# Two samples' attention buffers laid out apart, and the weight splits and the samples' steps put in a written-out order

**Profile.** One profiled execution on the slowest core, in us unless ns is written; L12 is line 12 of the kernel. 1 busy time (PEld: TensorE's weight loads), 2 busy tenths in 40 slices (PEclk: granted clock), 3 DMA queues, 4 the chain that ended last, 5 costly groups with the idle time before them and its releaser, 6 DMA issues. The chain is left out here.

```text
span 396.1 us, 7650 instructions; the slowest of 8 cores (393.0 to 396.1 us)
## 1 busy us (share of the span) xinstructions
PE 247.6 (63%) x3052; PEld 184.9 (47%) x3052; DVE 225.7 (57%) x498; ACT 147.3 (37%) x276; POOL 165.9 (42%) x183
## 2 busy tenths in 40 slices
PE   0225987599877585868498416921208998786770
PEld 0112445246656463646155304521207887676760
DVE  2476547545716625575409656378575957785630
ACT  1016340345444014121525404643415675553540
POOL 6610404180833200511405073265542557777633
PEclk9999995599989868555558855675557999998995
DMA  8968200023232000130202131322541332333321
GB/s 189 221 136 198 78 3 16 7 61 81 60 86 62 2 2 2 41 102 1 80 2 60 40 102 40 99 76 65 149 124 41 50 53 43 48 48 46 48 24 20
DMA packets 21603, 25.79 MB, mean 65 GB/s; under 512 B 4268, under 2 KB 16816, under 8 KB 21568
## 3 DMA queue, kind: packets, MB, share of 16 engines
q1 hardware_dynamic: 18112, 21.18, 20.3%
q0 software_dynamic: 3456, 4.13, 7.3%
HBM read 22.37 MB, written 2.93 MB: 64 GB/s over the span
## 5 line engine op out<-in xcount | busy, mean ns | idle before, releaser
L551 POOL TENSOR_TENSOR wexps<-stage,wexps 128x576 f16<-128x576 f32 (+2 forms) x32 | 47.1, 1491 | 24.0 <-ACT wexps L1243 23.9
L876 PE MATMUL banks<-ident,z 108*128 108x108 f16 x108 | 10.7, 273 | 52.5 <-DVE z L1418 52.5
L851 POOL DMA_INDIRECT out_dram<-yg,row_out x18 | 31.6, 1756 | 25.8 <-DMA out_dram<-yg,row_out 16.3
L842 POOL DMA_INDIRECT xg<-z_rows,row_in x18 | 29.6, 1646 | 16.5 <-DVE row_in L1654 7.2
L876 PEld LDWEIGHTS banks<-ident,z 108*128 108x128 f16 x108 | 8.5, 131 | 55.2 <-DVE z L1418 46.3
L788 POOL TENSOR_SCALAR rstd<-mv 108x3 f32<-108x3 f32 x8 | 2.1, 264 | 75.8 <-DVE mv L1391 75.7
L1710 DVE TENSOR_TENSOR he<-he,he 128x384 f16<-128x384 f32 x36 | 19.8, 558 | 20.8 <-ACT he L1348 19.5
L1243 ACT ACTIVATE wexps<-stage 128x768 f16<-128x768 f32 (+1 forms) x32 | 23.3, 757 | 6.4 <-DMA stage<-in_L_ffn_W_dram 4.7
L1295 ACT ACTIVATE prob<-banks 108x1800 f32<-108x1800 f32 x6 | 10.0, 1671 | 30.3 <-PE banks L999 30.3
L1248 ACT ACTIVATE xT<-banks 128x972 f16<-128x972 f16 x10 | 9.8, 982 | 30.1 <-PE banks L876 30.0
L1347 ACT ACTIVATE he<-banks 128x384 f32<-128x384 f32 x36 | 17.7, 491 | 7.1 <-PE banks L1183 6.3
(11 more groups left out here) (244 smaller groups left out, 681.9 us busy)
## 6 DMA issues: line engine op xcount, KB each, us to landing
stage<-in_L_ffn_W_dram SPq DMA_DIRECT2D x16, 288.0 KB, 3.1
stage<-in_L_ffn_W_dram SPq DMA_DIRECT2D x8, 384.0 KB, 3.4
stage<-in_L_ffn_W_dram SPq DMA_DIRECT2D x16, 192.0 KB, 3.9
xin_first<-in_x_dram SPq DMA_DIRECT2D x6, 392.0 KB, 6.5
xin_last<-in_x_dram SPq DMA_DIRECT2D x6, 392.0 KB, 7.9
z_rows<-z SPq DMA_DIRECT2D x2, 324.0 KB
stage<-in_L_attn_mlp_w_dram SPq DMA_DIRECT2D x2, 288.0 KB, 3.2
out_dram<-hx SPq DMA_DIRECT2D x2, 243.0 KB
```

Of the source, the lines that this page charges most:

```text
L551: engine.tensor_tensor(dst[1], stage[slot_of[k]][r, 0:n], dst[0][r], ALU.subtract).then_inc(done, 1)
L842: pool.indirect_dma_start(out=xg[i % NXG][:, :], out_offset=None, in_=z_rows, in_offset=rows_of(row_in, i))\
L851: pool.indirect_dma_start(out=out, out_offset=rows_of(row_out, i), in_=yg[i % NYG][:, :], in_offset=None, compute_op=ALU.add).then_inc(add ...
L876: ins = nc.tensor.transpose(o[:, part * L + t * P:part * L + (t + 1) * P], s.x16[:, t, part * DA:(part + 1) * DA], ident16[0:P, 0:P])
```

**Starting point.**

| | before |
|---|---|
| time, median of 3 runs | 398.53 us (397.91 to 399.61) |
| the profiled execution's own time | 397.89 us |
| span of its slowest core (core 4) | 396.1 us |
| spans of the eight cores | 393.0 to 396.1 us |
| busy PE / DVE / ACT / POOL | 247.6 / 225.7 / 147.3 / 165.9 us |

**Task.**

```python
h = tokens(x, channel_weights) ++ txt                       # [324, 192]
# block, on layernorm(h)
xn  = ln(.)
ao  = softmax(mask(q k^T / 4), window 64, causal) v @ proj  # 12 heads of 16
so  = ln(linear_attention(elu(q2)+1, elu(k2)+1, v2) @ ssm_out)
x2  = x + (ao + so) @ out_w
h   = h + x2 + gelu(ln(x2) @ mlp_w1) @ mlp_w2
# experts, on z = layernorm(h)
gate = z @ Wg;  scores, idx = top_k(gate, 2)
y_e  = gelu(z @ W1[e] + b1[e]) @ W2[e] + b2[e]
h    = h + sum over the two chosen e of scores * y_e
```

**Change tried.**

- Each sample gets its own attention region and its own linear attention region, sample 0's in the memory of experts 1 to 4, sample 1's in that of experts 4 to 7. A piece now waits for one sample only.
- The interleaving of the two samples' steps is a list of turns (`TURNS`), in place of the sort by estimated lengths.
- How many pieces each engine splits after which step is a table for each engine (`CUTS`), in place of one rule (two pieces after some steps) with the low halves two steps behind.
- The masked keys `k_other` and `sk_other` are made by ACT (after `values`, and at `ssm` 0) in place of POOL.
- The bias rows are split at (0, qk, 0) in place of at norm1.

```diff
-        attention = Region(experts.start + EB, 20864)
-        linear_attention = Region(attention.start + attention.size, (NE - 1) * EB - attention.size)
+        attention = [Region(experts.start + at, EB) for at in (EB, 2 * EB + 27168)]
+        linear_attention = [Region(experts.start + at, 27168) for at in (2 * EB, 2 * EB + 27168 + 10432)]
...
-        BEHIND = {("reduce", 0): 22.1}
+        TURNS = ((0, 12), (1, 2), (0, 1), (1, 3), (0, 1), (1, 2), (0, 1), (1, 1), (0, 2), (1, 3), (0, 1), (1, 5), (0, 1), (1, 1),
+                 (0, 1), (1, 1), (0, 1), (1, 1), (0, 2), (1, 1), (0, 2), (1, 1), (0, 2), (1, 1), (0, 3), (1, 1), (0, 1), (1, 1),
+                 (0, 1), (1, 1), (0, 1), (1, 1), (0, 2), (1, 2), (0, 2), (1, 1), (0, 1), (1, 1), (0, 2), (1, 1), (0, 1), (1, 1),
+                 (0, 2), (1, 1), (0, 2), (1, 2), (0, 1), (1, 1), (0, 1), (1, 1), (0, 1), (1, 2), (0, 2), (1, 11))
+        CUTS = dict(act={(0, "reduce", 2): 1, (0, "norm0", None): 1, (1, "reduce", 0): 1, (1, "reduce", 1): 1, (1, "reduce", 2): 2,
...
+                        (0, "x2_T", None): 3, (0, "mlp", 0): 1, (1, "so_out", None): 2, (1, "norm2", None): 2, (0, "mlp", 3): 1,
+                        (0, "mlp", 5): 1, (0, "mlp", 6): 1, (1, "sum_T", None): 1, (1, "out", None): 1, (0, "norm4", None): 1,
+                        (1, "mlp", 2): 2, (1, "mlp", 5): 2},
+                    dve={(0, "tokens", None): 1, (1, "reduce", 0): 3, (0, "ssm", 1): 1, (0, "so_T", None): 1, (1, "ssm", 1): 1,
+                        (0, "sum_T", None): 1, (1, "so_T", None): 1, (0, "mlp", 3): 1, (1, "mlp", 2): 1, (1, "z_T", None): 1},
+                    pool={(0, "norm0", None): 1, (0, "norm1b", None): 1, (0, "x_T", None): 1, (1, "reduce", 0): 1, (1, "reduce", 3): 1,
...
+                        (0, "x2_T", None): 1, (1, "so_T", None): 1, (1, "so_out", None): 2, (1, "norm2", None): 4,
+                        (1, "proj", None): 1, (0, "z", None): 2, (1, "mlp", 1): 1})
...
-        AT_ATTENTION_END = NPB + PER_EXPERT
-        AT_LINEAR_END = NPB + PER_EXPERT * EA
-        def cuts(order):
-            early = dict(norm0=2, norm1=2, qk=2, scores=2, probs=2)
-            late = dict(ssm=2, so_T=1, norm2=1, proj=2, out=2, norm3=1, norm3b=1, x2_T=1, mlp=1, norm4=2, z=2,
-                        gate=len(all_pieces))
...
-        LOW_BEHIND = {"dve": 2, "pool": 2}
+        FREED = {NPB + PER_EXPERT: (0, ("o", NR - 1)), NPB + 2 * PER_EXPERT: (0, ("so_T", NR - 1)),
+                 NPB + 4 * PER_EXPERT: (1, ("o", NR - 1)), NPB + 5 * PER_EXPERT: (1, ("so_T", NR - 1))}
...
+        def cuts(engine):
+            mine = [k for k in range(len(all_pieces)) if engine == "act" or on_pool[k] == (engine == "pool")]
+            after, made = {}, 0
+            for step in order_of(engine):
+                count = CUTS[engine].get(step, 0)
+                after[step] = mine[made:made + count]
+                made += count
...
-            def other_keys(s, c):
-                wait_read(pool, s, ("qk", 2 * c + 1))
-                pool.tensor_scalar(s.k_other[:, c, :, :], s.k[:, c, :, :], other_rows[:, c:c + 1], None, ALU.mult).then_inc(s.k_other_ready, 1)
...
-                        pe.wait_ge(s.k_other_ready, r)
+                        pe.wait_ge(s.k_other_ready, chunk_of(r) + 1)
...
-                if k == AT_ATTENTION_END:
-                    for s in samples:
-                        wait_full(act, s, ("o", NR - 1))
-                if k == AT_LINEAR_END:
-                    for s in samples:
-                        wait_full(act, s, ("so_T", NR - 1))
+                if k in FREED:
+                    n_of, name = FREED[k]
+                    wait_full(act, samples[n_of], name)
...
+                for c in range(2):
+                    wait_read(act, s, ("qk", 2 * c + 1))
+                    A(s.k_other[:, c, :, :], s.k[:, c, :, :], ACT.Copy, scale=other_rows[:, c:c + 1]).then_inc(s.k_other_ready, 1)
...
+                if k == 0:
+                    for c in range(2):
+                        act.wait_ge(s.elu_lo, 2 * c + 2)
+                        A(s.sk_other[:, c, :, :], s.sk[:, c, :, :], ACT.Copy, scale=other_rows[:, c:c + 1]).then_inc(s.sk_other_ready, 1)
```

More of the change, by code:

```diff
@@ L182, in early_fusion_moe_kernel @@
         spare_w = [spare.take(f"spare_w{i}", [128, EC], fp16) for i in range(2)]
-        EA = 1 + attention.size // EB
         wexps = experts.take("wexps", [128, NE, EC], fp16)
@@ L247, in __init__ @@
                 self.so2 = self.xn
-                r = attention.take
+                r = attention[n].take
                 self.q, self.k, self.k_other = (r(f"{m}{n}", [128, 2, 2, L], fp16) for m in ("q", "k", "k_other"))
@@ L252, in __init__ @@
                 self.va = heads(self.va_rows)
-                r = linear_attention.take
-                self.before_keys = linear_attention.at
+                r = linear_attention[n].take
+                self.before_keys = linear_attention[n].at
                 self.sqT, self.skT = r(f"sqT{n}", [128, 2, L]), r(f"skT{n}", [128, 2, L])
@@ L372, in early_fusion_moe_kernel @@
         ]
-        LENGTHS = dict(reduce=2.6, patches=1.2, tokens=5.5, norm0=1.5, norm1=2.5, norm1b=3.0, x_T=2.0, qk=4.0, values=4.0,
-                       scores=6.2, probs=6.2, ssm=4.0, ao_split=1.5, ao_T=1.5, so_T=3.0, so_out=3.0, norm2=1.2, proj=3.5,
-                       sum_T=1.5, out=3.5, norm3=1.0, norm3b=1.5, x2_T=1.5, mlp=2.2, norm4=2.0, z=2.5, z_T=1.5, gate=3.0)
-        BEHIND = {("reduce", 0): 22.1}
-        def order_of(engine):
[L381 to L389, removed]
+        TURNS = ((0, 12), (1, 2), (0, 1), (1, 3), (0, 1), (1, 2), (0, 1), (1, 1), (0, 2), (1, 3), (0, 1), (1, 5), (0, 1), (1, 1),
[3 rows of a table added]
@@ new lines, in early_fusion_moe_kernel @@
+        CUTS = dict(act={(0, "reduce", 2): 1, (0, "norm0", None): 1, (1, "reduce", 0): 1, (1, "reduce", 1): 1, (1, "reduce", 2): 2,
+                        (1, "reduce", 3): 3, (1, "reduce", 4): 2, (0, "values", None): 1, (1, "reduce", 5): 1, (0, "scores", 0): 1,
+                        (1, "norm0", None): 1, (1, "norm1", None): 1, (1, "scores", 0): 1, (1, "scores", 1): 1, (0, "probs", 2): 3,
+                        (1, "probs", 1): 1, (0, "ssm", 2): 1, (0, "ssm", 3): 2, (0, "ssm", 4): 3, (0, "so_T", None): 1,
+                        (1, "ssm", 0): 2, (0, "norm2", None): 1, (1, "ssm", 2): 3, (0, "sum_T", None): 1, (0, "out", None): 2,
+                        (0, "x2_T", None): 3, (0, "mlp", 0): 1, (1, "so_out", None): 2, (1, "norm2", None): 2, (0, "mlp", 3): 1,
[4 more added lines that the diff above has]
+                    pool={(0, "norm0", None): 1, (0, "norm1b", None): 1, (0, "x_T", None): 1, (1, "reduce", 0): 1, (1, "reduce", 3): 1,
+                        (1, "reduce", 4): 1, (1, "tokens", None): 1, (0, "probs", 0): 2, (1, "values", None): 1, (0, "probs", 1): 1,
+                        (0, "scores", 2): 1, (1, "probs", 1): 1, (0, "scores", 3): 1, (0, "ssm", 0): 1, (1, "scores", 2): 1,
+                        (0, "ssm", 1): 5, (1, "probs", 2): 1, (0, "ssm", 2): 1, (1, "scores", 3): 1, (0, "so_out", None): 1,
+                        (0, "norm2", None): 3, (1, "ao_T", None): 2, (0, "norm3", None): 1, (0, "norm3b", None): 1,
+                        (0, "x2_T", None): 1, (1, "so_T", None): 1, (1, "so_out", None): 2, (1, "norm2", None): 4,
+                        (1, "proj", None): 1, (0, "z", None): 2, (1, "mlp", 1): 1})
@@ L391, in early_fusion_moe_kernel @@
+        def order_of(engine):
+            made, order = [0] * S, []
+            for n, count in TURNS:
+                order += [(n, name, k) for name, k in STEPS[made[n]:made[n] + count]]
+                made[n] += count
+            assert made == [len(STEPS)] * S, made
+            return order
         read_before = {}
@@ L531, in early_fusion_moe_kernel @@
         on_pool = [k >= NPQ and kind in POOL_KINDS for k, (kind, *_) in enumerate(all_pieces)]
+        def cuts(engine):
[5 more added lines that the diff above has]
+                made += count
+            assert made == len(mine), (engine, made, len(mine))
+            return after
         def wait_cut(eng, count):
@@ L801, in elu_rest @@
                 pool.tensor_tensor(dst[:, m // 2, 1, :], src[:, m // 2, :], dst[:, m // 2, 0, :], ALU.subtract).then_inc(s.elu_lo, 1)
[L802 to L805, removed]
             def add_h0(s):
@@ L809, in add_h0 @@
                 pool.tensor_tensor(s.hx[:, :, :], s.hx[:, :, :], s.h0[:, :, :], ALU.add).then_inc(s.h0_done, 1)
[L811 to L814, removed]
             def scores(s, r):
@@ L818, in scores @@
                     elu_rest(s, m)
-            low_after = lows("pool")
+            low_after = cuts("pool")
             def after(n, name, k):
                 for m in low_after[n, name, k]:
-                    if on_pool[m]:
-                        cut_low(nc.gpsimd, pool, m)
+                    cut_low(nc.gpsimd, pool, m)
             run_steps("pool", dict(
```

(19 more changed lines are left out.)

**After the run.** The edit saved 5.7% of the run time.

| | before | after |
|---|---|---|
| time, median of 4 runs each | 398.22 us (396.79 to 399.61) | 378.43 us (374.01 to 384.71) |
| ratio | | 0.943 (95%: 0.937 to 0.949) |
| the profiled execution's own time | 397.89 us | 384.71 us |
| spans of the eight cores | 393.0 to 396.1 us | 368.6 to 382.9 us |

The change makes the kernel 5.7% faster, some 22.8 us by the ratio (398.22 x 0.0573). Ratios leave out executions in a second, slower state of the chip, so they differ from the quotient of the medians, and the profiled execution after was a slow one. Its rows are shown from core 4, the fastest of the eight; they show how the steps follow each other, and medians over all eight cores show what they are worth.

What follows compares the result with a forecast made beforehand. No engine is full up to the experts; a chain of short DVE, POOL, PE and ACT steps, with weight splits in its way, bounds the block's end. Savings 2.8 + 5.3 + 7.4 = 15.5 us; 398.5 - 15.5 gives 383 us, range 373 to 393.

Steps and rivals of the forecast that it cites:

- three savings that made the sum: Places where the end of the block's chain should shrink: 2.8 + 5.3 + 7.4 = 15.5 us less.
- The second sample's last norm: DVE's scaling, 7.3 us together, read as held up by POOL's back-to-back splits; 5.3 us less.
- The routing: From its first result to the first gather, 12.4 us with DVE splits and a late store; 7.4 us less.
- The first sample's last norm: Two POOL splits of 2.83 us stand before the second half of work DVE waits for; 2.8 us less.
- No net gain: In attention, new turns and splits may gain or lose a few microseconds; with the masked keys' move, counted as nothing.
- The masked keys: Four POOL operations, 7.6 us, move to ACT, which has room; little was on the chain, no net gain counted.
- The other side: Early splits wait for loads or a buffer on ACT, delay both samples over 20 us; near 404 us, slower 0.05.
- The expert tiles: After the block, 18 in a chain of gathers and scatters, stay as they are and only start earlier.

**Why the prediction was right, and where it was not.**

The prediction was 383 us, from 15.5 us less; by the ratio it became 22.8 us less. The direction and the range held. Of the three savings that made the sum, two had the mechanism right and were somewhat too small, and the third was read at the wrong step and far too small. One step failed: that the new interleaving and the splits in attention come to nothing. They cost time ahead of the second sample's MLP, and what the sum left out behind that point more than paid for it, so the closeness of the forecast owes something to luck.

**The main cause.** Of the splits of the experts' weights only one small piece, of biases (0.95 and 0.35 us on DVE), is left behind the block's last norm, and none stands in the chain. Over the eight cores the time from the end of the last MLP to the first gather of the expert tiles fell from 30.6 us to 15.7. With the interleaving alone it stayed at 30.7 us; with the new buffers and splits of the experts alone, under the old interleaving, it fell to 15.7 us. So these 14.9 us belong to the splits' placing, with the buffers that allow it; the two were not tried apart. The stretch ahead of it, from the norm in front of the second sample's MLP to that MLP's end, fell from 40.9 to 30.7 us; with the experts' splits and buffers alone to 31.5, with the interleaving alone to 37.9. Here too the splits gave most. Against this stands their price in attention (below): the splits and buffers alone made the time 0.983 of that before, the interleaving alone 0.976, and the whole change 0.943, more than the two apart, for with the new turns the splits come 14.4 us late to the second sample's MLP and with the old ones 19.0.

**The second sample's last norm: right in mechanism, 1.1 us too small.** I read 7.3 us for three short scalings on DVE as DVE held up by POOL's splits, and expected 5.3 us less, because the first sample's three had taken 1.96 us. That was no quiet measure, POOL was busy beside these too: in the changed kernel the three take 0.96 us. With four splits put back on POOL beside them, on which nothing waits there, they took 6.04 us, and the kernel 385.1 us, against 378.4 for the changed kernel and 379.8 for another version of it timed in the same series. The cause is thus POOL's work running beside DVE, and neither the order on an engine nor a semaphore.

**The routing: right in the main, somewhat too small.** I expected 12.4 us from the routing's first result to the first gather to become 5. It became 4.0 us on every core; over the cores it had been 12.9 us (11.9 to 16.0), a gain of 8.9 and not 7.4. I named two causes, DVE's splits ahead of the places and the late store of the rows. They were not equal: at the median core DVE reached the first places 9.6 us after the routing's first result and now does so after 1.3. The store came last by little: from the end of the row indices to the gather went 1.6 us before (0.9 to 2.5) and 0.95 after. All that is left are the steps of the routing itself: 1.2 us on TensorE, 1.2 us for the places and one selection on DVE, the row indices, and 0.9 us until the gather is issued.

**The first sample's last norm: read at the wrong step, and much too small.** I took off 2.8 us for two POOL splits in front of this norm's second half. The rows of the kernel before, core 4, show another order:

```profile
227.69 0.88 POOL L790 TENSOR_TENSOR rstd<-rstd,mhalf 108x3 f32<-108x3 f32 x1
228.54 2.86 POOL L551 TENSOR_TENSOR wexps<-stage,wexps 64x768 f16<-64x768 f32 x2
231.69 0.89 POOL L790 TENSOR_TENSOR rstd<-rstd,mhalf 108x3 f32<-108x3 f32 x1
232.61 2.08 DVE L1408 SCALAR_TENSOR_TENSOR xn<-xn,rstd,lnw 108x192 f32<-108x192 f32 x3 [5.43 <-POOL rstd L790]
236.13 2.03 DVE L1397 TENSOR_SCALAR xn<-hx,mv,rstd 108x192 f32<-108x192 f32 x3
```

POOL gives the first sample's deviation, then does the two splits, then gives the deviation for the norm ahead of the second sample's MLP, and that is the one for which DVE waits 5.43 us (L1408); the first sample's scaling (L1397) stands behind it in DVE's order. From the start of the second sample's norm to the end of the first sample's scaling the two norms together took 15.7 us before, 10.8 with the experts' splits and buffers alone, 13.0 with the interleaving alone, and 8.7 in the changed kernel. The 4.9 us of the splits are the 2.86 us that stood ahead and 1.0 and 1.1 us by which POOL, busy beside them, lengthened the two DVE steps (2.08 to 1.08, 2.03 to 0.95). So this place gave 7.0 us and not 2.8, and the MLP behind it, which the sum did not name, some 3 more.

**"No net gain" for the turns and for the splits inside attention: this step failed.** It was put at nothing. The two have opposite signs, and the splits' price is the larger. At the norm ahead of the second sample's MLP the turns alone are 8.0 us sooner than the kernel before (218.9 to 210.9), and the changed kernel is 14.4 us later than the turns alone, 6.4 later than before. (The kernel with POOL's work put back beside the last norm is the same up to here, and its trace has 222.4 us, 3.5 later than before; so the net is 3 to 7 us.) The experts' splits and buffers alone, under the old turns, come 19.0 us late to this point. The gain of the turns is one of order: TensorE works in order, and the old turns made it wait 4.13 us for the second sample's norm before the first sample's second round of scores, which began at 81.2 us and with the new turns at 69.7 (one core of each trace). At the last MLP's end the turns alone are 11.4 us sooner, and that kernel took 0.976 of the time before. Rows of the changed kernel, core 4, show part of the splits' price:

```profile
169.25 4.14 POOL L550 TENSOR_TENSOR wexps<-stage,wexps 64x768 f16<-64x768 f32 x3 [7.44 <-ACT wexps L1226]
169.35 4.25 DVE L1408 TENSOR_TENSOR z<-xn,z 108x192 f16<-108x192 f32 x1
...
200.99 4.81 DVE L1552 TENSOR_TENSOR bm<-bm,bm 128x324 f16<-128x324 f32 x1
201.35 4.10 POOL L550 TENSOR_TENSOR wexps<-stage,wexps 128x576 f16<-128x576 f32 x3
...
205.85 1.68 PE L1074 MATMUL banks<-wm,bm 128*108 128x192 f16 x9 [4.11 <-DVE bm L1552]
```

These two DVE operations take 0.35 and 0.49 us when POOL is quiet, so the same conflict that left the last norm came back at two places further ahead, 8.2 us in all on DVE. Behind the second TensorE stood 4.11 us, and 3.8 to 4.1 us on six of the eight cores, where before no wait in this stretch was over 1.5 us; behind it the granted clock was 0.50 (206 to 212 us, the level of 1.2 GHz) after 1.00 (198 to 202), and five matmuls of one kind took 1.22 us that take 0.75 with the turns alone. Over the cores, from the second sample's linear attention's norm to the norm ahead of its MLP it takes 21.5 us, with the turns alone 16.2: so some 5 of the 14.4 us lie here. Another 5.4 are there at the first sample's second round already, and their cause stays open. The 16 pieces of the block's own weights are not it: with them put back where they were, every step came within 1 us of the changed kernel. The bias rows, which the change moves from ahead of the first keys to between keys and values, are a rival that was not tried alone: with them there and the new turns the first round's maxima begin at 60.0 to 61.1 us over the cores, with the turns alone, bias rows where they were, at 55.8.

**The masked keys: right.** I saw little in their move from POOL to ACT. With them back on POOL the kernel took 379.8 us, ratio 0.951 (0.940 to 0.961) to the kernel before, overlapping the changed kernel's 0.943 (0.937 to 0.949), and its steps in the trace came no later.

**The other side did not come about, but it exists.** I named 404 us for splits placed early that wait for loads and hold up both samples. With all the new splits under the old interleaving the kernel took 411.5 us: DVE stood 9.12 us for a weight's first half ahead of the first norm, that norm began 9.8 us late, the first round of scores 18.9 us late, and the last MLP ended 27.0 us late. In the changed kernel the turns keep these splits behind the first sample's first norms.

**The expert tiles: right.** They take 103.3 us from the first gather to the end before and 103.5 us after.

The parts together: 6.4 us lost up to the norm ahead of the second sample's MLP; 7.0 gained in the two norms there and 3.1 in the MLP, 6.4 in the last norm, 8.9 in the routing. That is 19 us; the first gather is 20.0 us sooner in the trace, and the times differ by 22.8. The remainder fits the spread between executions: the kernel that is the same up to the last norm reached the last MLP's end at 253.2 us and not 256.1, and with the 15.7 us of the changed kernel behind it the first gather would come 22.8 us sooner than before.

**What to carry to other kernels.**

Background work on an in-order engine has a place, and the place has a price: keep it away from the stretches where the chain of waits is made of the shortest steps, for a split of 1.5 us beside a norm's step of 0.4 us can cost the split's time. Work that is moved away is paid for somewhere else, so compare at a few points of the chain, and not only at the end. A table that ties such work to named steps holds only for the order of steps it was written with, so the two are changed and tested together. When two samples' steps are interleaved, look up in the rows whose step an engine waits for. When a short DVE operation shows several microseconds, look first at what POOL runs in the same stretch, and measure it by putting that work back alone.

**What the runs showed of the hardware.**

A DVE operation of 0.35 us stood not for one POOL operation but for three in a row: 4.25 us beside 4.14 us of POOL. Beside four (5.70 us) the first of three DVE scalings took 4.5 us and ended 0.1 us behind the third POOL operation, the second ended behind the fourth, and all three took 6.04 us. Waiting thus lasted through a run of POOL's operations, or most of it, and did not end at the next gap between two; how the two engines take turns the rows do not say.
